# Keys and query latents split before they are transposed, and transposed by DMA

## What was changed

Keys and latents are scaled and split into f16 parts while tokens are still on partitions: ScalarE writes the high parts within the head loop, VectorE the low parts. The sync engine then issues 22 DMA transposes from SBUF to SBUF: four of 1024 columns (four token tiles of 256) for the latents' high parts, sixteen of 256 for their low parts, two of 2048 for the keys. GpSimd no longer scales the latents. The transposes of the router's keys move into head 11, their copy by ScalarE into head 13, and the head loop's buffers WT to other memory. The first projection waits for all the transposes.

```diff
-        KR = xnT[:, 1, :].rearrange("p (j n) -> p j n", n=P)
+        KHL = xnT[:, 1, :].bitcast(F16).rearrange("p (l j n) -> p l j n", l=2, n=P)
...
-        QA = lot(4 * T // 2).bitcast(F16).rearrange("p (k t) -> p k t", k=4)
+        QA = lot(4 * T // 2).bitcast(F16).rearrange("p (l j c t) -> p l j c t", l=2, c=2, t=P)
+        QAH = [work[:, at[0] + 512 * g:at[0] + 512 * g + 512] for g in range(3)] + [qa_last]
+        QAH = [a.bitcast(F16).rearrange("p (n t) -> p n t", n=4) for a in QAH]
+        QAL = AL[:, :, 0:P].bitcast(F16)
...
+            def keys_across(l, semaphore):
+                sp.wait_ge(semaphore, 2)
+                sp.dma_start_transpose(KT[:, l, :].rearrange("p (j t) -> p j t", t=P),
+                                       KHL[:, l, :, :].rearrange("p j n -> p (j n)")).then_inc(s_ktd, 16)
+
+            def queries_across(g):
+                a = slice(4 * g, 4 * g + 4)
+                sp.wait_ge(s_qahi, 4 * g + 4)
+                sp.dma_start_transpose(QA[:, 0, a, :, :].rearrange("p j c t -> p (j c) t"),
+                                       QAH[g].rearrange("p n t -> p (n t)")).then_inc(s_qad[g], 16)
+                for j in range(4 * g, 4 * g + 4):
+                    sp.wait_ge(s_qalo, j + 1)
+                    sp.dma_start_transpose(QA[:, 1, j, :, :], QAL[:, j, :]).then_inc(s_qad[g], 16)
+
+            queries_across(0)
+            keys_across(0, s_khi)
+            keys_across(1, s_klo)
+            for g in range(1, QB):
+                queries_across(g)
             sp.wait_ge(s_rowsw, 1)
             sp.dma_start(rows_v[:, :, R_WT:R_W], ROWS[:, :, R_WT:R_W]).then_inc(s_rowsd, 16)
...
-            pool.wait_ge(s_rr, 1)
-            for j in range(NB):
-                pool.tensor_scalar(AL[:, j, 0:A_KV], AL[:, j, 0:A_KV], rr[:, 0, j:j + 1], 1.0, ALU.mult,
-                                   ALU.mult).then_inc(s_qan, 1)
...
+            def qa_high(j):
+                act.activation(QAH[j // 4][:, j % 4, :], AL[:, j, 0:A_KV], ACT.Copy, scale=rr[:, 0, j:j + 1])\
+                    .then_inc(s_qahi, 1)
...
-                if hd == 6:
+                if 2 <= hd < 10:
+                    if hd == 2:
+                        act.wait_ge(s_rr, 1)
+                    for j in range(2 * hd - 4, 2 * hd - 2):
+                        qa_high(j)
+                if hd == 5:
 
                     act.wait_ge(s_v, 1)
-                    act.activation(KR[:, :, 0:RK], V[:, :, :], ACT.Copy).then_inc(s_kr, 1)
+                    act.activation(KHL[:, 0, :, 0:RK], V[:, :, :], ACT.Copy).then_inc(s_khi, 1)
+                    act.wait_ge(s_kr, 1)
+                    act.activation(KHL[:, 0, :, RK:P], ROPA, ACT.Copy).then_inc(s_khi, 1)
+                if hd == 13:
+
+                    act.wait_ge(s_selt, 1)
+                    act.activation(KEYT, bank[:, 6:8, :].rearrange("p a n -> p (a n)"), ACT.Copy).then_inc(s_key, 1)
...
-            for g in range(QB):
-                act.wait_ge(s_kt, g + 1)
-                act.activation(KT[:, 0, g * S:(g + 1) * S], bank[:, 4 + g, :], ACT.Copy).then_inc(s_khi, 1)
-            for m in range(2 * QB):
-                g, c = m // 2, m % 2
-                act.wait_ge(s_qa, m + 1)
-                act.activation(QA[:, 2 * c, g * S:(g + 1) * S], bank[:, 4 + m % 4, :], ACT.Copy).then_inc(s_qahi, 1)
...
+            def qa_low(g):
+                for j in range(4 * g, 4 * g + 4):
+                    dve.wait_ge(s_qahi, j + 1)
+                    low_scaled(QAL[:, j, :], AL[:, j, 0:A_KV], rr[:, 0, j:j + 1], QAH[g][:, j % 4, :]).then_inc(s_qalo, 1)
...
-            for n in range(2, 4):
-                values_out_low(n)
+            values_out_low(2)
+            dve.wait_ge(s_khi, 2)
+            dve.tensor_tensor(KHL[:, 1, :, 0:RK], V[:, :, :], KHL[:, 0, :, 0:RK], ALU.subtract).then_inc(s_klo, 1)
+            dve.tensor_tensor(KHL[:, 1, :, RK:P], ROPA, KHL[:, 0, :, RK:P], ALU.subtract).then_inc(s_klo, 1)
+            qa_low(1)
+            values_out_low(3)
             combined_low(0)
+            qa_low(2)
             values_out_low(4)
+            qa_low(3)
...
-            pe.wait_ge(s_kr, 2)
-            pe.wait_ge(s_wte, NH)
-            for g in range(QB):
...
-                for n in range(4):
-                    ins = pe.transpose(bank[:, 4 + g, n * P:(n + 1) * P], KR[:, 4 * g + n, :], ident)
-                ins.then_inc(s_kt, 1)
...
-            for m in range(2):
-                qa_t(m)
...
             pe.wait_ge(s_lovo, HP)
             pe.wait_ge(s_pelo, 2)
-            pe.wait_ge(s_qalo, 2)
-            project(0, 0, 0)
-            project(1, 0, 1)
-            for m in range(2, 2 * QB):
-                qa_t(m)
-
+            pe.wait_ge(s_loc, 4)
+            for g in range(QB):
+                pe.wait_ge(s_qad[g], 80)
+            pe.wait_ge(s_ktd, 32)
+            for m in range(3):
+                project(m, 0, m)
+            pe.wait_ge(s_wte, NH)
             pe.wait_ge(s_key, 1)
-            project(2, 0, 2)
-            pe.wait_ge(s_qalo, 2 * QB)
             queries(0, False)
```

More of the change, by code:

```diff
@@ L155, in mla_moe_kernel @@
         zrow = room(R_W)
+        qa_last = room(4 * P)
         assert at[0] <= B * HP * 2 * S
-        WT = [KT[:, n, :].bitcast(F32)[:, 0:320] for n in range(2)]
+        WT = [x_sb.rearrange("p j n -> p (j n)")[:, 3 * NB * E + 320 * n:3 * NB * E + 320 * n + 320] for n in range(2)]
         LR, SEL, EX = (x_sb.rearrange("p j n -> p (j n)")[:, i * NB * E:(i + 1) * NB * E]
@@ L229, in mla_moe_kernel @@
         s_rt, s_rte, s_a, s_al, s_ssq = (sem(n) for n in ("s_rt", "s_rte", "s_a", "s_al", "s_ssq"))
-        s_rv, s_rsd, s_rr, s_qan = (sem(n) for n in ("s_rv", "s_rsd", "s_rr", "s_qan"))
+        s_rv, s_rsd, s_rr = (sem(n) for n in ("s_rv", "s_rsd", "s_rr"))
         s_cb, s_wt, s_wte, s_cmb, s_vo = (sem(n) for n in ("s_cb", "s_wt", "s_wte", "s_cmb", "s_vo"))
@@ L235, in mla_moe_kernel @@
         s_ropk, s_den, s_rowsw = sem("s_ropk"), sem("s_den"), sem("s_rowsw")
-        s_v, s_kr, s_kt, s_khi, s_klo = (sem(n) for n in ("s_v", "s_kr", "s_kt", "s_khi", "s_klo"))
-        s_qa, s_qahi, s_qalo = sem("s_qa"), sem("s_qahi"), sem("s_qalo")
+        s_v, s_kr, s_khi, s_klo, s_ktd = (sem(n) for n in ("s_v", "s_kr", "s_khi", "s_klo", "s_ktd"))
+        s_qahi, s_qalo = sem("s_qahi"), sem("s_qalo")
+        s_qad = [sem(f"s_qad{g}") for g in range(QB)]
         s_sub, s_ex, s_sel, s_selk, s_selt, s_key = (
@@ L406, in _ @@
             pool.wait_ge(s_ropk, 3)
-            pool.tensor_tensor(KR[:, :, RK:P], ROPA, ROPB, ALU.add).then_inc(s_kr, 1)
-            pool.wait_ge(s_rr, 1)
-            for j in range(NB):
-                pool.tensor_scalar(AL[:, j, 0:A_KV], AL[:, j, 0:A_KV], rr[:, 0, j:j + 1], 1.0, ALU.mult,
-                                   ALU.mult).then_inc(s_qan, 1)
+            pool.tensor_tensor(ROPA, ROPA, ROPB, ALU.add).then_inc(s_kr, 1)
             pool.wait_ge(s_sel, 1)
@@ L579, in _ @@
                                    scale=gs[0:64, 1:2]).then_inc(s_hic, 1)
-            for g in range(QB):
-                act.wait_ge(s_kt, g + 1)
-                act.activation(KT[:, 0, g * S:(g + 1) * S], bank[:, 4 + g, :], ACT.Copy).then_inc(s_khi, 1)
-            for m in range(2 * QB):
-                g, c = m // 2, m % 2
-                act.wait_ge(s_qa, m + 1)
-                act.activation(QA[:, 2 * c, g * S:(g + 1) * S], bank[:, 4 + m % 4, :], ACT.Copy).then_inc(s_qahi, 1)
-                if m == 1:
-                    act.wait_ge(s_selt, 1)
-                    act.activation(KEYT, bank[:, 2:4, :].rearrange("p a n -> p (a n)"), ACT.Copy).then_inc(s_key, 1)
             def four_heads(g, m):
@@ L780, in _ @@
             dve.tensor_tensor(SEL, LR, logits, ALU.not_equal).then_inc(s_sel, 1)
+            qa_low(0)
             dve.tensor_tensor(EX, logits, M8[:, :, 0:1].broadcast_to([P, NB, E]), ALU.subtract).then_inc(s_sub, 1)
-            for n in range(2, 4):
-                values_out_low(n)
+            values_out_low(2)
[4 more added lines that the diff above has]
+            values_out_low(3)
             combined_low(0)
+            qa_low(2)
             values_out_low(4)
+            qa_low(3)
             dve.wait_ge(s_ex, 1)
@@ L1060, in _ @@
                 head_products(at_head)
-            pe.wait_ge(s_kr, 2)
-            pe.wait_ge(s_wte, NH)
-            for g in range(QB):
-                if g == 2:
+                if at_head == 11:
+                    pe.wait_ge(s_selk, 2)
                     pe.wait_ge(s_loc, 2)
-                for n in range(4):
-                    ins = pe.transpose(bank[:, 4 + g, n * P:(n + 1) * P], KR[:, 4 * g + n, :], ident)
-                ins.then_inc(s_kt, 1)
[L1072 to L1084, removed]
-            for m in range(2):
-                qa_t(m)
[L1089 to L1094, removed]
+                    for j in range(NB // 2):
+                        ins = pe.transpose(bank[:, 6 + j // 4, (j % 4) * P:(j % 4 + 1) * P],
```

(4 more changed lines are left out.)

## The computation

```python
q_a = rms_norm(h @ w_q_a, g_q_a)                  # 2048 tokens x 192: the query latents
q = (q_a @ w_q_b).reshape(B, S, H, Q_HEAD)        # 128 plain + 64 rotary channels a head
kv_a = h @ w_kv_a                                 # 64 latent + 64 rotary channels
kv_nope, k_pe = rms_norm(kv_a[..., :64], g_kv_a), apply_rotary(kv_a[..., 64:], cos, sin)
kv = (kv_nope @ w_kv_b).reshape(B, S, H, 128 + 128)
attn = einsum('bhqd,bhkd->bhqk', [q_nope, q_pe], [k_nope, k_pe]) * scale   # causal, softmax
out = einsum('bhqk,bhkd->bhqd', softmax(attn), v) @ w_o
```

## The kernel as it stood

| what | value |
|---|---|
| median of 3 runs (lowest to highest) | 597.37 us (596.9 to 597.45) |
| profiled execution, its own time | 596.55 us |
| its span | 594.7 us |
| TensorE busy (matmul) | 548.4 us, 92% |
| VectorE busy | 417.5 us, 70% |
| ScalarE busy | 337.0 us, 57% |
| GpSimd busy | 333.7 us, 56% |
| granted clock in slices of 1/40 span | 0.5 in slices 4 to 6 (45 to 89 us), 0.8 to 1.0 elsewhere |
| DMA, mean | 89 GB/s |

### Profiler output for the unedited kernel

The page is one execution under the profiler, slowest core; times in us unless marked ns, Lnnn a source line. Parts: engine busy times, 40 slices in busy tenths (PEclk is TensorE's granted clock), DMA queues, the critical chain, the costliest instruction groups (busy, mean ns, idle before and its releaser), DMA issues.

```text
span 594.7 us, 12559 instructions
## 1 busy us (share of the span) xinstructions
PE 548.4 (92%) x4058; PEld 358.5 (60%) x4058; DVE 417.5 (70%) x1108; ACT 337.0 (57%) x1054; POOL 333.7 (56%) x477
## 2 busy tenths in 40 slices
PE   2979997998989889999999999999999899998996
PEld 1645564655555556567566667556676566666885
DVE  5658255989899877777877877777777777775111
ACT  2761545665566666666665766666666665764000
POOL 0037012988888834656555566546666465764463
PEclk9995559999999999999999999999999999999998
DMA  8994031000000131443333343334333333421674
GB/s 273 224 364 146 1 84 32 1 2 1 0 0 1 3 103 21 115 104 73 93 84 78 99 82 89 82 72 101 81 100 81 78 86 79 102 41 19 207 217 144
DMA packets 63016, 52.95 MB, mean 89 GB/s; under 512 B 15600, under 2 KB 61552, under 8 KB 62704
## 3 DMA queue, kind: packets, MB, share of 16 engines
q1 hardware_dynamic: 55824, 42.36, 24.9%
q0 software_dynamic: 6144, 9.44, 9.5%
q10 hardware_dynamic: 992, 0.43, 0.3%
HBM read 38.86 MB, written 13.34 MB: 88 GB/s over the span
## 4 chain that ended last, share of the span: by engine, by line
PE 49%; DVE 7%; issue 5%; POOL 5%; ACT 1%; DMA 1%; POOLq 0%; SPq 0%; DVEq 0%
PE psum L1170 13%; PE psum L1159 13%; PE psum L1138 5%; PE psum L1140 4%; PE psum L1139 4%; PE psum L1190 4%; DVE small L900 3%; POOL work L487 2%; PE psum L1200 2%; POOL work L489 2%; PE psum L1142 1%; PE psum L1183 1%; DVE work L917 1%; DVE queries L834 1%; DMA first_by_slot<-first_tokens 1%
## 5 line engine op out<-in xcount | busy, mean ns | idle before, releaser
L439 POOL TENSOR_SCALAR work<-work,small 128x32 f32<-128x32 f32 (+15 forms) x224 | 112.5, 515 | 127.3 <-DVE small L906 127.2
L625 ACT ACTIVATE work<-psum,small 128x512 f32<-128x512 f32 (+3 forms) x256 | 132.8, 532 | 3.8 <-DVE small L900 3.0
L633 ACT ACTIVATE work<-psum 128x512 f32<-128x512 f32 (+3 forms) x128 | 56.9, 444 | 110.1 <-PE psum L1159 109.8
L1159 PE MATMUL psum<-constants,work 128*128 128x128 f32 x640 | 97.0, 282 | 0.6 <-DVE work L917 0.3
L900 DVE TENSOR_REDUCE small<-psum 128x2 f32<-128x832 f32 (+15 forms) x128 | 91.8, 717 | 6.9 <-PE psum L1142 6.3
L1170 PE MATMUL psum<-work,values 128*64 128x256 f32 x640 | 83.2, 389 | 9.1 <-DVE work L917 8.9
L1159 PEld LDWEIGHTS psum<-constants,work 128*128 128x128 f32 x640 | 68.0, 141 | 29.3 <-issue 19.4
L1106 PE MATMUL psum<-work 128*128 128x512 f16 x320 | 79.4, 379 | 1.6 <-DVE work L814 1.6
L917 DVE COPY work<-psum 128x512 f32<-128x512 f32 (+3 forms) x128 | 61.6, 481 | 22.4 <-PE psum L1159 20.9
L1138 PE MATMUL psum<-keys_t,queries 128*128 128x448 f16 (+15 forms) x256 | 70.6, 281 | 1.7 <-DVE queries L834 1.4
L1140 PE MATMUL psum<-keys_t,queries 128*128 128x448 f16 (+15 forms) x256 | 69.9, 279 | 0.0
(11 more groups left out here) (142 smaller groups left out, 956.8 us busy)
## 6 DMA issues: line engine op xcount, KB each, us to landing
work<-in_L_ffn_w_gate_dram SPq DMA_DIRECT2D x32, 192.0 KB
work<-in_L_ffn_w_up_dram SPq DMA_DIRECT2D x32, 192.0 KB
work<-in_L_ffn_w_down_dram SPq DMA_DIRECT2D x32, 192.0 KB
moe_sums<-queries SPq DMA_DIRECT2D x1, 4224.0 KB, 16.7
work<-moe_sums SPq DMA_DIRECT2D x32, 128.0 KB, 2.6
queries<-in_L_attn_h_dram SPq DMA_DIRECT2D x4, 512.0 KB, 9.0
queries<-in_L_attn_w_o_dram SPq DMA_DIRECT2D x1, 2048.0 KB, 29.5
token_rows<-work SPq DMA_DIRECT2D x1, 2048.0 KB, 21.4
```

What stands on the lines that cost most here:

```text
L439: pool.tensor_scalar(x, x, rinv[:, g % 4, s:s + 1], 1.0, ALU.mult, ALU.mult).then_inc(s_nrm[s], 1)
L625: ins = act.activation(PR[g % 4][:, s, 0:n], bank[:, 2 * (g % 2) + s, 0:n], ACT.Exp, bias=nmax[:, g % 4, s:s + 1], accum_out=sums[:, g % 4 ...
L633: act.activation(PT[:, c, 1, 0:n], bank[:, 5, 0:n], ACT.Copy).then_inc(s_pte[1], 1)
L1159: ins = pe.transpose(bank[:, 4 + s, k * P:(k + 1) * P], PR[g % 4][:, s, k * P:(k + 1) * P], ident)
```

## Measured

Faster: a run takes 0.7% less time than it did.

The changed kernel takes 593.06 us (592.17 to 593.42), the kernel before, timed beside it, 597.13 us (596.62 to 597.45): a ratio of 0.993, 95% interval 0.9913 to 0.9948, or 4.07 us faster. The span of the profiled execution fell from 594.7 to 590.4 us.

A forecast was written before the change was run, and what follows sets the result against it. The prediction took a string of steps between head loop and query loop, ending in VectorE's first rotation, as the bound: 6.8 - 1 - 1, nearly 5 us gained, giving 592.6 us, range 588 to 620.

The forecast's parts named there:

- The 24 evictions: Behind the head loop: twelve evictions on each of two engines leave the path; VectorE's first rotation waited behind its low halves until 99.69 us.
- The first rotation 6.8 us earlier: Start of the steady query loop: VectorE's first rotation starts near 93 us instead of 99.69, and the lead is kept.
- the low half of the combined weights: Ahead of the first projection: the work left there, ended at 88.8 us before; with router-key transposes added, projection at 90.7.
- one projection at half clock: Between projection start and first rotation: one projection takes some 2.1 us, so the rotation starts near 93 us.
- The eight router-key transposes in the head loop: Head loop on TensorE: eight transposes add 1.8 us, sized from sixteen taking 3.68 us at half clock.
- The clock: First projections: without the dense transposes ahead, they must earn the clock's rise themselves; about 1 us lost.
- TensorE's removed work: Behind the head loop: the key transposes (3.68 us) and the latent transposes leave the path.
- ScalarE's crowding: Head loop: sixteen scaled copies and two key copies mostly fit in 16.2 us of waiting; crowded heads may cost 1 us.
- the sum of nearly 5: Whole kernel: 6.8 us gained, less 1 for the clock and 1 for crowded heads.
- The DMA transposes: From about 54 us on: 3.15 MB at 512 KB per 3.8 us need 23 us, done near 80, in time.
- The rival, that they come late: DMA at a third of the rate or less: end at 122 us, projections wait some 30, about 622 us; slower 0.35.

## Afterwards

### Why the prediction was right

- **The main cause.** The 24 evictions of transposed keys and latents, twelve on ScalarE and twelve on VectorE, stood between the head loop and the query loop; VectorE's last six ran back to back from 96.1 to 99.7 us, and its first rotation stood behind them. With the evictions alone left out of the kernel before, and every transpose kept on TensorE, the stretch from the head loop's first weight copy to the first query transposes fell from 58.67 to 53.78 us, and the time from 597.7 to 591.79; with the whole change the stretch fell to 54.18, and the time from 597.13 to 593.06 us. The splits still take place, but within the head loop, where ScalarE and VectorE had idle time.
- **The first rotation 6.8 us earlier.** It came 6.86 us earlier (92.83 instead of 99.69 us), 0.40 of that by a head loop that happened to start sooner. The reasons held one by one: the low half of the combined weights sets the start (90.12 us, projections at 90.4; 90.7 was forecast), and behind it stands one projection at half clock (2.4 us, 2.1 in the forecast). The eight router-key transposes in the head loop were sized at 1.8 us and cost 1.7, with ScalarE's copy of them: with both moved behind the loop it lasted 41.89 us, as before, instead of 43.59.
- **The clock, sized too small.** With 16 idle transposes in TensorE's 3.4 us gap, the granted clock rose between 88 and 90 us, the first four projections took 4.48 instead of 7.31 us, and the kernel 589.0 us; the stretch shrank by 2.95 us. Of these, 1.16 fall ahead of the first rotation, and the forecast had them in its one projection at half clock. The other 1.79 fall behind it, where the forecast set aside about 1. In other words, what the change took from TensorE was also what had raised its clock.
- **TensorE's removed work gave nothing net.** The forecast named the key transposes (3.68 us) and the latent transposes among what leaves the path. With 48 transposes put back where the change had removed 48, the kernel took 592.44 us, no slower: they fill the gap, and pay for the rest by the clock they raise. By themselves they are not free: beyond the first 16, the other 32 made the stretch 2.55 us longer (53.78 against 51.23), and in the kernel before, once its evictions were left out, leaving out the 48 as well took 1.85 us more off it (51.93 against 53.78).
- **ScalarE's crowding, sized too large.** 1 us was set aside for sixteen scaled copies and two key copies in the head loop; the loop did not get longer by them at all (41.89 us with them and without them). That the sum of nearly 5 came near the measured 4.07 is in part luck: from the first rotation to the first query transposes the lead fell by 1.97 us, where 1 was forecast, the crowding cost 0 where 1 was forecast, and the two errors cancel. Another 0.6 us was lost between there and the end of the span; what took it stays open.
- **The DMA transposes: in time, for another reason than given.** They were sized by bytes, 3.15 MB in 23 us, done near 80 us. Their issue added up to 31.4 us, and the last landed near 87.8, only some 2 us ahead of need. Up to 256 KB the price is by the instruction: 1.24 us for 64 KB, 1.35 for 256 KB; the 512 KB ones took 2.25. The rival, that they come late, was real and near: with the four high-part transposes cut into sixteen, the same bytes, projections started at 99.43 us and the kernel took 600.76 us, slower than before the change.

### What to carry to other kernels

Between two dense phases, look for the engine whose program order holds back the first instruction of the next phase; here it was VectorE behind its evictions more than TensorE behind its transposes: with the evictions alone left out the stretch lost 4.89 us, more than the whole change took off (4.49). Work of that kind belongs in a phase where its engine idles. When work leaves TensorE just ahead of a matmul phase, read the granted clock of the stretch behind it, and count DMA transposes by the instruction before counting their bytes.

### What the hardware showed beyond what was expected

- TensorE was busy through the whole head loop, 10.00 us of the ten from 70 to 80, at a granted clock of 0.50; behind the loop, in these traces, the clock rose while or after transposes or projections followed one another. Useless work in an idle gap made this kernel 3 to 4 us faster (2.95 us in the stretch, 589.0 against 593.06 us in the medians).
- A DMA transpose from SBUF to SBUF occupied the sync engine's queue for 1.24 us at 64 KB and 2.25 us at 512 KB. The Trainium skill, "DMA: Bandwidth & Descriptors", section "Rules for kernel authors", says that a transfer under 64 KB pays mostly overhead. No transpose here was under 64 KB; at 64 KB it still is mostly overhead, since 256 KB took only 0.11 us more.
- The Trainium skill, "Advanced Engine Details and Errata", section "X-Bar Transpose (TRN2)", expects 350 to 400 GB/s of such transposes. No stretch here showed that: with the DMA engines at 0.9 of their time or more, the 64 and 256 KB ones moved 201 to 224 GB/s, and the keys' at most 277. Ordinary transfers of the same kernel, from 45 to 50 us, moved 364 GB/s at a share of 1.03. Rates of the first kind are seen in these two rows, which are DMA share in tenths and GB/s in 40 slices of 74 to 80 us of the changed kernel:

```profile
DMA  0000008999999947920000029600000069300000
GB/s 3 1 0 0 0 17 188 224 217 215 203 205 201 205 84 154 212 58 3 1 0 0 0 60 213 148 15 0 1 0 0 0 138 222 75 2 1 0 0 0
```

- GpSimd held VectorE up: beside a memset, a 0.17 us instruction took 4.57 us. In the kernel before, the sixteen value scalings took 6.4 us (471 ns each) while GpSimd scaled the latents; in the changed kernel, without that, 3.2 us (280 ns). The Trainium skill, "GPSIMD Engine Reference", section "1. Specifications", says that GpSimd's SBUF interfaces are shared with VectorE, with contention for VectorE instructions of a two-port mode or with two SBUF inputs; the trace agrees in that VectorE was held until the memset ended (11.46 and 11.43 us), but doesn't show the mode of the instruction. It gained nothing in time here, since the head loop was TensorE's.
